# One-core transformer block: a hand-written hand-over from attention to the dense layer, and first expert rows made by matmul

### What is the reference?

```python
x = x + tanh(g_xattn[0]) * L0_xattn(ln(x), ctx)   # fp8-rounded projections, 8 groups, self and cross attention
x = x + tanh(g_ffn[0])   * L0_ffn(ln(x))          # 8 experts computed densely, weighted by a softmax over the best two
x = x + tanh(g_xattn[1]) * L1_xattn(ln(x), ctx)   # 16 small causal attentions
x = x + tanh(g_ffn[1])   * L1_ffn(ln(x))          # top-1 routing, 8 experts of capacity 160

# L0_ffn: for each expert e
h = silu(x @ W1[e].T) * (x @ W2[e].T);  y += w[..., e] * (h @ W3[e].T)

# L1_ffn
ranks = cumsum(one_hot(argmax(logits))) - 1       # tokens of rank < C = 160 are kept
dispatch = einsum('tec,th->ech', sec_mask, tokens)
eout = gelu(dispatch @ wi[e]) @ wo[e]
out = einsum('tec,ech->th', combine_weights, eout)
```

### What was edited?

- Stage one's pipeline stops after step 63. Its drain is written out by hand, for each engine, and the dense layer's first three rounds stand in it; the second product of rounds 0 to 2 comes before the last pairs' outputs.
- The dense layer's first products run three rounds ahead instead of two. Its accumulators move from banks 6 and 7 to banks 4 and 5, gating from banks 3 and 4 to 1 and 6; buffers (`WT`, `sA`, `tB`, `HHH`, `HHL`, `W3H`) get other places; VectorE splits one slice of `W12` instead of three, GpSimd the rest.
- The first half's norm is begun earlier; the norms, statistics and gating of the second half come in later rounds.
- The first expert's rows are no longer read back from `DIN`: VectorE compares each token's rank with a table of slots, which gives a zero-one matrix `OH`, and 16 matmuls of the normed tokens with it write the transposed rows to PSUM. The second expert's transposes stand in the first expert's product down, before its last bank; expert 1's weights are loaded after the dense layer. The first chunk's routing comes one step earlier.

```diff
-        WT = over("WT", [P, WT_BUFS, TB])
+        WT = place("WT", [P, WT_BUFS, TB], F32, at=prob_at)
+        at = XQ_at
         sA = over("sA", [P, 2, TB])
         tB = over("tB", [P, 2, TB])
         HHH = over("HHH", [P, 2, TB], F32R)
+        assert at <= CAT_at
+        at = region2
         HHL = over("HHL", [P, 2, TB], F32R)
         W3H = over("W3H", [P, NJ, DM], F32R)
         W3L = place("W3L", [P, NJ, DM], F32R, at=w3_at)
-        assert at <= nc.sbuf_usable_end, at
+        assert at <= region2 + SLOT, at
...
-            for n in range(UNITS + LAG_F):
+            for n in range(UNITS):
                 step(n, lambda lag, n=n: n - lag if 0 <= n - lag < UNITS else None)
...
-        SIDE = (3, 4)
-        W12_AT = {UNITS + 2: (0,), UNITS + 3: (1,), UNITS + 4: (2,), UNITS + 5: (3,), UNITS + 6: (4, 5)}
-        W12_AHEAD, W3_AHEAD, DVE_LOWS = 6, 3, 3
+        SIDE = (1, 6)
+        YBANK = 4
+        DVE_LOWS, AHEAD = 1, 3
+        W12_AT = {3: (6, 7), 4: (8, 9), 5: (10,)}
+        W3_AT = {3: (3, 4), 4: (5,), 5: (6, 7), 6: (8, 9), 7: (10,)}
...
-            sp.wait_ge(O_done, UNITS)
             for v in range(NBLK * NJ):
                 blk, j = divmod(v, NJ)
+                if v < 2:
+                    sp.wait_ge(PT_done, UNITS - 1 + v)
+                elif v < WT_BUFS:
+                    sp.wait_ge(O_done, UNITS - 3 + v)
...
-            for e in (0, 4, 5, 6):
+            for e in (1, 0, 4, 5, 6):
...
-                if n == UNITS + 1:
-                    tokens_transposed(NT, Z["nt_raw"])
-                if n == UNITS + 2:
-                    tokens_transposed(NTH, Z["nt_hi"])
-                    act.wait_ge(Z["w12_in_s"], 16 * KD)
-                if n == UNITS + 4:
-                    gap_exponential(0)
-                for j in W12_AT.get(n, ()):
-                    split_w12_high(j)
-                if n == UNITS + 5:
-                    act.wait_ge(Z["gap_exp"], 1)
-                    nc.scalar.activation(r8[:, 5, 0:TPB], r8[:, 1, 0:TPB], ACT.Silu)
-                if n == UNITS + 7:
-                    silu(0)
-                if n == UNITS + 8:
-                    silu(1)
 
             schedule(step)
 
-
-            act.wait_ge(F_done, UNITS)
-            act.wait_ge(Z["w3_in_s"], 16)
-            for j in range(W3_AHEAD):
-                split_w3_high(j)
-            for v in range(NBLK * NJ):
+            def low_part(v):
+
                 if v >= 2:
-                    silu(v)
                     act.wait_ge(Z["y_done"], v - 1)
                 act.wait_ge(Z["hh_raw"], v + 1)
                 nc.scalar.activation(HHH[:, v % 2], tB[:, v % 2], ACT.Identity).then_inc(Z["hh_hi"], 1)
-                if v + W12_AHEAD < NJ:
-                    split_w12_high(v + W12_AHEAD)
-                if v + W3_AHEAD < NJ:
-                    split_w3_high(v + W3_AHEAD)
-                if v in (2, 3):
-                    tokens_transposed_late(v - 2)
-                if v == 6:
+
+            L = UNITS - 1
+            exponentials(L - 3, (L - 3) % G)
+            tokens_transposed(NT, Z["nt_raw"])
+            tokens_transposed(NTH, Z["nt_hi"])
+            out_scale(L - 5, (L - 5) % G)
+            evacuate_probs(L - 4, (L - 4) % G)
+            exponentials(L - 2, (L - 2) % G)
+            evacuate_queries(L - 1, (L - 1) % G)
+            evacuate_keys(L - 1, (L - 1) % G)
+            out_scale(L - 4, (L - 4) % G)
+            evacuate_probs(L - 3, (L - 3) % G)
+            act.wait_ge(Z["w12_in_s"], 16 * KD)
+            split_w12_high(0)
+            evacuate_queries(L, L % G)
+            gap_exponential(0)
+            exponentials(L - 1, (L - 1) % G)
+            evacuate_keys(L, L % G)
+            out_scale(L - 3, (L - 3) % G)
+            evacuate_probs(L - 2, (L - 2) % G)
+            split_w12_high(1)
+            out_scale(L - 2, (L - 2) % G)
+            exponentials(L, L % G)
+            act.wait_ge(Z["gap_exp"], 1)
+            nc.scalar.activation(r8[:, 5, 0:TPB], r8[:, 1, 0:TPB], ACT.Silu)
+            silu(0)
+            evacuate_probs(L - 1, (L - 1) % G)
+            split_w12_high(2)
+            silu(1)
+            act.wait_ge(Z["w3_in_s"], 16)
+            split_w3_high(0)
+            low_part(0)
+            evacuate_probs(L, L % G)
+            out_scale(L - 1, (L - 1) % G)
+            low_part(1)
+            split_w12_high(3)
+            split_w3_high(1)
+            out_scale(L, L % G)
+            silu(2)
+            split_w12_high(4)
+            low_part(2)
+            split_w3_high(2)
+            split_w12_high(5)
+
+            for v in range(3, NBLK * NJ):
+                silu(v)
+                if v in (6, 7):
+                    tokens_transposed_late(v - 6)
+                low_part(v)
+                for j in W12_AT.get(v, ()):
+                    split_w12_high(j)
+                for j in W3_AT.get(v, ()):
+                    split_w3_high(j)
+                if v == 8:
...
+            def add_attention(b):
+                dve.wait_ge(F_done, G * b + G)
+                dve.wait_ge(gate_done, 1)
+                nc.vector.scalar_tensor_tensor(X[:, b, :], pF[:, 0:DM], gate[:, 4:5], X[:, b, :],
+                                               ALU.mult, ALU.add).then_inc(res_done, 1)
...
+            def weigh(v):
                 dve.wait_ge(Z["tb_done"], v + 1)
                 dve.wait_ge(wt_in[v % WT_BUFS], weights_landed(v))
                 tt(tB[:, v % 2], tB[:, v % 2], WT[:, v % WT_BUFS], ALU.mult).then_inc(Z["hh_raw"], 1)
-                if v == NJ:
-                    add_mixture(0)
+
+            def hidden_low(v):
                 if v >= 2:
                     dve.wait_ge(Z["y_done"], v - 1)
                 dve.wait_ge(Z["hh_hi"], v + 1)
                 tt(HHL[:, v % 2], tB[:, v % 2], HHH[:, v % 2].bitcast(F32), ALU.subtract)\
                     .then_inc(Z["hh_done"], 1)
-                if v == 1:
+
+            L, Q = UNITS - 1, UNITS // 2 - 1
+            maxima(L - 3, (L - 3) % G)
+            head_stats(L, L % G)
+            head_norm(L - 1, (L - 1) % G)
+            out_round(Q - 3)
+            add_attention(NB - 2)
+            probs_norm(L - 3, (L - 3) % G)
+            maxima(L - 2, (L - 2) % G)
+            head_norm(L, L % G)
+            tokens_low((slice(None), slice(None), slice(0, TB)), 1, 1)
+            dve.wait_ge(O_done, UNITS - 4)
+            best(0)
+            probs_norm(L - 2, (L - 2) % G)
+            mixture_hot(0)
+            maxima(L - 1, (L - 1) % G)
+            mixture_weights(0)
+            out_finish(Q - 3)
+            probs_norm(L - 1, (L - 1) % G)
+            out_round(Q - 2)
+            split_w12_first(0)
+            maxima(L, L % G)
+            dve.wait_ge(O_done, UNITS - 2)
+            weights_transposed(0, SIDE[0])
+            out_finish(Q - 2)
+            out_round(Q - 1)
+            probs_norm(L, L % G)
+            out_finish(Q - 1)
+            times_silu(0)
+            weigh(0)
+            times_silu(1)
+            weigh(1)
+            hidden_low(0)
+            hidden_low(1)
+            out_round(Q)
+            times_silu(2)
+            weigh(2)
+            out_finish(Q)
+            hidden_low(2)
+            for i in PARTS[1][:-1]:
+                dve.wait_ge(res_done, i + 1)
+                tile_stats(1, i)
...
+            for v in range(3, NBLK * NJ):
+                times_silu(v)
+                weigh(v)
+                if v == NJ:
+                    add_mixture(0)
+                hidden_low(v)
+                if v == 3:
+                    add_attention(NB - 1)
+                    dve.wait_ge(res_done, NB)
+                    tile_stats(1, NB - 1)
+                    nc.vector.tensor_copy(tri[:, :], tcol["tri"])
+                    nc.vector.memset(ones[:, :], 1.0).then_inc(Z["tri_done"], 1)
+                    nc.vector.memset(zeros[:, 0:ROW - 1], 0.0)
+                    nc.vector.memset(zeros[:, ROW - 1:ROW], 1.0).then_inc(Z["zeroed"], 1)
+                if v == 4:
                     tile_norms(1)
-                if v in (3, 4):
-                    tokens_low((slice(None), v - 3, slice(TB, 2 * TB)), v - 1, v - 1)
-                if v == 5:
+                if v in (6, 7):
+                    tokens_low((slice(None), v - 6, slice(TB, 2 * TB)), v - 4, v - 4)
+                if v == 7:
                     best(1)
-                if v == 6:
                     mixture_hot(1)
-                if v == 7:
+                if v == 8:
                     mixture_weights(1)
-                if v == 8:
                     weights_transposed(1, SIDE[1])
...
+            def first_rows(c):
+
+                for i in range(*CHUNKS[c]):
+                    last = nc.vector.tensor_scalar(OH[:, i], tcol["slot"], w8[:, i, 0:1], None, ALU.is_equal)
+                last.then_inc(Z["hot_rows"], 1)
...
+                if c < len(CHUNKS) - 1:
+                    first_rows(c)
...
                     chunk_best(0)
```

(182 more changed lines are left out.)

35 lines of the change are left out of this document (8 added, 27 removed).

### What does the profiler show before the change?

One profiled execution on the slowest core, in us unless ns is written; L12 is line 12 of the kernel. 1 busy time (PEld: TensorE's weight loads), 2 busy tenths in 40 slices (PEclk: granted clock), 3 DMA queues, 4 the chain that ended last, 5 costly groups with the idle time before them and its releaser, 6 DMA issues.

```text
span 670.6 us, 13522 instructions
## 1 busy us (share of the span) xinstructions
PE 599.4 (89%) x4107; PEld 545.2 (81%) x4107; DVE 500.5 (75%) x1504; ACT 470.8 (70%) x1457; POOL 386.8 (58%) x744
## 2 busy tenths in 40 slices
PE   4788999999999999999999968889999885299995
PEld 4677889989989989899999966678888675299994
DVE  6898999999999999999999966847664776100011
ACT  6798999999999999999999985444232552122221
POOL 3689988887888878878777820634010144711222
PEclk8879999999999999999999985989999997599998
DMA  8851000000000000000004110667730660580000
GB/s 302 331 94 33 1 1 2 1 2 2 1 1 2 1 1 1 2 1 2 1 2 173 41 64 1 185 220 218 214 105 16 258 277 32 154 243 28 16 19 16
DMA packets 20871, 51.45 MB, mean 77 GB/s; under 512 B 3094, under 2 KB 11874, under 8 KB 18368
## 3 DMA queue, kind: packets, MB, share of 16 engines
q1 hardware_dynamic: 18688, 45.34, 20.2%
q0 software_dynamic: 2112, 5.25, 3.3%
HBM read 45.81 MB, written 7.13 MB: 79 GB/s over the span
## 4 chain that ended last, share of the span: by engine, by line
PE 64%; DVE 20%; ACT 5%; issue 5%; POOL 5%; DMA 1%; POOLq 0%; DVEq 0%; SPq 0%; ACTq 0%
PE PS L1379 10%; PE PS L1497 7%; PE PS L1406 6%; PE PS L1382 6%; PE PS L1666 6%; PE PS L1420 5%; PE PS L1677 5%; PE PS L1398 4%; PE PS L1429 4%; PE PS L1413 3%; PE PS L1542 3%; DVE heads L948 3%; DVE st L941 3%; DVE nmax L935 1%; ACT prob L621 1%
## 5 line engine op out<-in xcount | busy, mean ns | idle before, releaser
L470 POOL TENSOR_TENSOR sm<-sm,consts 128x6 f32<-128x6 f32 (+2 forms) x75 | 118.5, 1579 | 5.9
L1379 PE MATMUL PS<-WL,XQ 128*128 128x256 f32 x384 | 102.9, 303 | 5.8 <-DVE XQ L913 3.3
L621 ACT ACTIVATE prob<-PS,nmax 128x128 f32<-128x128 f32 x256 | 96.2, 458 | 7.0 <-DVE nmax L935 6.7
L1379 PE MATMUL PS<-WH,XQ 128*128 128x256 f32 x384 | 97.5, 288 | 0.0
L948 DVE TENSOR_SCALAR heads<-heads,sm 128x128 f32<-128x128 f32 x320 | 91.3, 353 | 1.4 <-POOL sm L470 1.2
L655 ACT ACTIVATE CAT<-PS,rsm 128x128 bf16<-128x128 f32 x256 | 79.2, 474 | 10.4 <-PE PS L1420 10.4
L941 DVE BATCH_NORM_STATS2 st<-heads 128x6 f32<-128x128 f32 x384 | 80.0, 276 | 2.9 <-ACT V L614 1.9
L458 POOL TENSOR_TENSOR sm<-st 128x6 f32<-128x6 f32 (+2 forms) x75 | 19.1, 254 | 108.7 <-DVE st L1195 57.4
L1379 PEld LDWEIGHTS PS<-WL,XQ 128*128 128x128 f32 x384 | 75.4, 196 | 7.6 <-DVE XQ L913 3.5
L1379 PEld LDWEIGHTS PS<-WH,XQ 128*128 128x128 f32 x384 | 75.7, 197 | 0.0
L1406 PE MATMUL PS<-KT,QT 128*128 128x128 f32 x512 | 68.8, 278 | 3.8 <-ACT prob L621 3.8
(11 more groups left out here) (210 smaller groups left out, 1574.1 us busy)
## 6 DMA issues: line engine op xcount, KB each, us to landing
WI<-wiwo SPq DMA_DIRECT2D x8, 1024.0 KB, 8.3
WO<-wiwo SPq DMA_DIRECT2D x8, 1024.0 KB, 8.2
wraw<-wqkv SPq DMA_DIRECT2D x7, 768.0 KB, 9.9
W<-w SPq DMA_DIRECT2D x3, 1408.0 KB, 7.4
WX<-wkvx SPq DMA_DIRECT2D x8, 256.0 KB, 10.4
WP<-wproj POOLq DMA_DIRECT2D x4, 512.0 KB, 5.2
WT<-wrow SPq DMA_DIRECT2D x8, 256.0 KB, 3.7
ein<-zeros SPq DMA_DIRECT2D x16, 80.6 KB, 2.2
```

The costliest lines, as they stand in the source:

```text
L470: tt(rows(8, 1), rows(9, 1), const(0, 1), ALU.pow).then_inc(hrstd, 1)
L621: last = nc.scalar.activation(prob[:, g % 2, j], pS[:, j], ACT.Exp, bias=nmax[:, g % 2, j:j + 1], accum_out=psum_[:, g % 2, j:j + 1])
L1379: mm(pP[:, at // 512, at % 512:at % 512 + 256], XQ[:, b % 2, t, k], W[:, g, k, at:at + 256], start=(k == 0 and W is WL), stop=(k == KD - 1 ...
```

### What were the times without the change?

| | |
|---|---|
| device time, median of 3 runs | 671.77 us (670.96 to 672.28) |
| profiled execution, its own time / span | 672.38 / 670.6 us |
| PE busy | 599.4 us, 89% |
| DVE busy | 500.5 us, 75% |
| ACT busy | 470.8 us, 70% |
| POOL busy | 386.8 us, 58% |
| chain that ended last | PE 64%, DVE 20%, ACT 5%, issue 5%, POOL 5% |

### What did the forecast say?

The drain was taken as a latency chain, then gating on VectorE; the second expert as limited by scatters and read back, with TensorE full afterwards. 671.8 - 11 - 7.5 = 653.3 us; 80% range 646 to 661.

### What happened to the run time?

The edit cost 0.54% of the run time.

| | before | changed |
|---|---|---|
| device time, median of 13 runs each | 670.96 us (667.85 to 674.09) | 673.49 us (672.36 to 676.76) |
| ratio to before | | 1.0054 (95% interval 1.0038 to 1.0070) |
| profiled execution, its own time / span | 672.38 / 670.6 us | 672.36 / 670.5 us |
| PE / DVE / ACT / POOL busy | 599.4 / 500.5 / 470.8 / 386.8 us | 598.9 / 498.6 / 469.5 / 390.4 us |

What follows compares the result with a forecast made beforehand.

Steps and rivals of the forecast that it cites:

- The 11 us in the drain: Stage one's drain and first dense rounds: about two thirds of 17.1 us lost TensorE time won, 11 us on the path.
- The strongest way to the other side: Drain: VectorE waiting for one late result holds all engines, costs 10 us, eats routing's gain: about 674 us; slower 0.04.
- The routing, 7.5 us: At the routing: matmul-made rows feed the first expert, second expert starts at 589.4 against 596.12 us; net 7.5 us won.
- The granted clock: First expert's first product: slow at lower clock, 7.53 us against the next's 4.35; waiting for read back may lose 1 to 2.

Runs made afterwards that it cites:

- The two single edits that helped: Changed kernel with ScalarE's split of the fourth up-weight slice earlier: 670.29 us; changed kernel with the norm, last attention add and SyncE's loads later: 670.69 us.

### Why was the prediction wrong?

The prediction was 653 us, with 11 us won in the drain and the first dense rounds and 7.5 us at the routing. The kernel took 673.49 us, 0.54% more than before (interval 0.38 to 0.70%).

**Main cause.** The hand-written drain starts the dense layer 15.1 us sooner, and the dense layer then gives back all of it and 2.8 us more, mainly because independent work stands behind late results in the engines' fixed lists. Measured from stage one's last context projection, the first dense product starts after 21.5 us instead of 36.6, and the dense layer ends after 146.7 us instead of 143.9. In between, TensorE waits 17.0 us where it waited 5.9, its first products take 67.5 us instead of 63.7 (the slow ones behind the waits), and about 3 us are work of stage one's last units that now stands behind the start. With the same work and only four orders changed (an inverse deviation on GpSimd, an attention add and norm with the gating on VectorE, one split on ScalarE, one wait with its loads on SyncE's queue) the kernel took 660.16 us and the dense layer ended after 135.7 us, with 9.0 us of waits and 64.1 us of first products. That difference, 13.3 us, is the cost of the orders that these edits reach, and it is more than the whole slowdown. In the traces 10.9 us of it stand at the dense layer's end and 1.5 us behind it.

**The 11 us in the drain: the loss was seen at its place, and its gain on the path is the step that failed.** The prediction counted 17.1 us of lost TensorE time in four windows (390 to 420 and 430 to 440 us) and took two thirds of it, 11 us, as won on the path. Counted in the same way those windows still lose 13.5 us in the changed kernel, and by the end of the dense layer nothing is won: it comes 2.8 us later. The start of the dense layer did move by more than 11 us, by 15.1 us, but a stage that starts sooner ends sooner only if each of its suppliers does too. The new waits of the interleaving were put at nothing in the sum. The longest was to be read from the kernel: GpSimd's norm of the second half stood ahead of the splits of slices seven to eleven, and that norm needs the very last output of stage one, which the change had moved behind round 2. In the changed kernel's trace GpSimd stands idle for 8.61 us in front of it, and TensorE waits 5.55 us and then runs a product of 2.75 us in 5.20.

**The strongest way to the other side: its mechanism is what happened, with its chance far too low.** It said that a fixed order waiting for one late result would cost 10 us instead of saving 11, about 674 us; any slowdown got a chance of 0.04. That its time is so near the measured 673.49 us is luck, since it adds 10 us lost and 7.5 us won, where the drain and the dense rounds lost 2.8 us by the traces (3.8 us in the medians, with the routing left as before) and the routing alone won 1.8 us. It named VectorE in the drain, while the lists in which needed work stood behind the late result were those of GpSimd and SyncE, in the dense rounds. That the add goes through several lists is shown by the failed edit: with the norm moved on GpSimd and VectorE alone the kernel took 674.03 us, since the next load of mixture weights stood in SyncE's list behind the same add and landed 5.81 us after its issue. With the loads moved too it took 670.69 us.

**The routing, 7.5 us: the direction right, the size wrong by four times.** With the first expert's rows made by matmuls in the kernel before, and nothing else, it took 668.92 us against 670.74 beside it, 1.8 us less (ratio 0.9968, interval 0.9939 to 0.9996). Without that part the changed kernel took 674.50 us, so it is not what made the change slow. The prediction had the limit right: the second expert waits for all scatters and a read back of 8 us. It let the scatters start up to 3 us sooner and priced the new matmuls and comparisons at under 1 us. Both steps were wrong. In the trace of the kernel with the rows alone, the 8 matmuls for the first four blocks take 4.0 us in front of the last chunk's ranks (the next 8 take 2.4 us), the first scatter starts at 568.33 us (568.29 before) and the last at 579.09 us (577.41 before). The transposes and the last quarter of the first expert's second product, behind the read back, took 3.0 us where the prediction put 1.4. So the second expert's first product begins at 592.8 us where 589.4 were forecast, and 596.0 were measured before. It then runs somewhat slower, in 4.6 us against 4.35, after TensorE's wait of 2.17 us.

**The granted clock: right in kind.** Before, the first expert's first product took 7.53 us after a wait of 9.81 us and four short transposes; the granted clock was 0.50 from 584 to 588 us. Behind the new matmuls it took 4.61 us, with the clock at 1.00 from 580 to 584 us. This fits the Trainium skill's page "TensorE: Matmul & The Clock Gate", section "What's actually happening", by which the array is throttled by default and activity releases it. That gain stood ahead of the wait for the read back, and so most of it was not on the path.

**What stays open.** The kernel with all four orders changed still waits 5.3 us for two gated products. 4.3 us of it stand at the change from the first half of the tokens to the second, and the twelve matmuls behind that wait take 5.26 us. The changed kernel has the same wait and the kernel before has none there. By the lists it comes with first products running three rounds ahead instead of two: TensorE then asks for a gated product that VectorE makes only behind the first half's add and statistics. No run tests this. The share of the gating's place within the 13.3 us was not measured alone. The two single edits that helped won 3.2 and 2.8 us; the rest of 7.3 us belongs to the gating's place and to the edits' acting together.

### What carries over to other kernels?

When a stage is interleaved with the next one, list for every engine and every DMA queue what stands behind the last result of the old stage, and ask of each item whether it needs it. Here such orders, a weight split and a load that did not need the late result among them, cost 13.3 us and turned a gain into a loss. When a wait is taken out and the time stays, look for the same late result in the next list before concluding that the engines are full: one edit gave nothing, and the same edit with the queue's order changed gave 2.8 us. When work is taken off a chain of scatter and read back for one consumer, price the next consumer, who still waits for the whole chain.

### What did the runs show of the hardware?

- A wait of TensorE can cost more than its length. Behind 5.55 us of idle time, twelve matmuls took 5.20 us instead of 2.75; the window's granted clock is 0.67, between the lower level of 1.2 GHz (0.5) and the upper of 2.4 GHz, and it was 1.00 in the windows before the wait. A single such matmul took 0.63 us there, against 0.39 us at 401 us. Not every wait has this price. In the same trace, from the first start to the last end, the twelve took 2.91 us in a row, 2.99 us behind 1.46 us of idle time and 3.06 us behind 2.54 us, but 4.58 us behind 2.74 us (at 460 us, with 1.85 us of the gate's small products before the wait). And the same wait can go either way: an output product of stage one, behind 2.46 us of idle time in both kernels, took 1.05 us in the changed kernel's trace and 1.89 us in that of the kernel with one split put earlier, an edit that changes only what comes later.
- VectorE and GpSimd hold each other up. A split of a 128x512 slice takes VectorE 0.68 us (at 414.9 us in the kernel before, with GpSimd idle) and GpSimd 1.26 us at its quickest. In the changed kernel VectorE's split began 0.26 us behind GpSimd's and took 1.76 us:

```profile
398.94 1.48 POOL L509 TENSOR_TENSOR W12L<-W,W12H 128x512 fp32r<-128x512 f32 x1 [10.13 <-ACT W12H L700]
...
399.20 1.76 DVE L1122 TENSOR_TENSOR W12L<-W,W12H 128x512 fp32r<-128x512 f32 x1
```

  In the kernel before the two began together, and there GpSimd's took the longer time and VectorE's did not:

```profile
417.83 1.84 POOL L496 TENSOR_TENSOR W12L<-W,W12H 128x512 fp32r<-128x512 f32 x1 [27.85 <-ACT W12H L683]
...
417.84 0.68 DVE L1068 TENSOR_TENSOR W12L<-W,W12H 128x512 fp32r<-128x512 f32 x1
```

  The Trainium skill's page "GPSIMD Engine Reference", section "1. Specifications", says that GpSimd's SBUF interfaces are shared with VectorE and that there is contention with VectorE instructions that have two SBUF inputs. The trace agrees. There is no fixed factor: in each pair one engine's instruction is longer by about what was left of the other's, 1.08 us for VectorE in the first (1.22 us of GpSimd's were left), 0.58 us for GpSimd in the second (VectorE's took 0.68). So splits moved from VectorE to GpSimd are not free for VectorE while both run.
- A small load behind large ones on one queue is late. The mixture weights of a round (256 KB in two loads) landed 2.72 us after the issue at 408 us with little else under way. In the kernel with the norm moved but the loads left in place, they landed 5.81 us after it, behind the second attention's weights and context (192 and 1024 KB) and with 1024 KB of an expert's weights issued 1.3 us later. Which of the two kept them was not tested.
